# An attention loop with its step order rewritten: scores, outputs, scores, both pairs of maxima, then turned tiles, and maxima 48 blocks ahead instead of 44

**Profiler page.** The page is one execution under the profiler, slowest core; times in us unless marked ns, Lnnn a source line. Parts: engine busy times, 40 slices in busy tenths (PEclk is TensorE's granted clock), DMA queues, the critical chain, the costliest instruction groups (busy, mean ns, idle before and its releaser), DMA issues. The chain is left out here.

```text
span 914.9 us, 14996 instructions
## 1 busy us (share of the span) xinstructions
PE 812.0 (89%) x5027; PEld 544.0 (59%) x5027; DVE 568.3 (62%) x994; ACT 467.4 (51%) x963; POOL 306.0 (33%) x291
## 2 busy tenths in 40 slices
PE   4897799999999999999988984489999999999995
PEld 3693233333333333333323862389999999999994
DVE  3775888887787888888851794545455343443442
ACT  1450277776676776777777364354343333333331
POOL 4564200001201101000822384365465443444432
PEclk9897699999999999999999785599999999999998
DMA  9021300323030221213222583153232222212211
GB/s 255 1 49 30 79 2 22 92 80 78 23 85 21 48 52 33 67 26 87 83 60 71 175 284 132 33 158 76 63 58 40 47 39 40 42 36 46 39 32 19
DMA packets 49234, 61.80 MB, mean 68 GB/s; under 512 B 16708, under 2 KB 43186, under 8 KB 48660
## 3 DMA queue, kind: packets, MB, share of 16 engines
q1 hardware_dynamic: 39688, 46.38, 18.2%
q0 software_dynamic: 8400, 12.12, 7.9%
q10 hardware_dynamic: 1076, 2.36, 1.0%
HBM read 32.73 MB, written 15.46 MB: 53 GB/s over the span
## 5 line engine op out<-in xcount | busy, mean ns | idle before, releaser
L1090 DVE TENSOR_REDUCE negmax<-m_ps 128x2 f32<-128x1024 f32 x256 | 305.9, 1220 | 56.7 <-PE m_ps L1159 56.2
L1058 ACT ACTIVATE probs<-s_ps 128x512 f32<-128x512 f32 x495 | 260.4, 606 | 103.8 <-PE s_ps L1196 103.7
L1196 PE MATMUL s_ps<-stack 56*128 56x512 f32 x495 | 160.7, 476 | 19.3 <-ACT probs L1058 17.1
L1196 PEld LDWEIGHTS s_ps<-stack 56*128 56x128 f32 x495 | 66.1, 186 | 174.0 <-ACT probs L1058 147.4
L1159 PE MATMUL m_ps<-stack 54*128 54x512 f32 x512 | 140.3, 456 | 11.9 <-DMA stack<-parts 5.2
L1210 PE MATMUL o_ps<-probs,v_aug 128*19 128x512 f32 x1024 | 136.7, 606 | 5.5 <-ACT o_sb L1065 4.6
L2041 PE MATMUL gate_bank<-weights,ht_hi 128*128 x630 | 127.1, 296 | 0.4 <-DVE ht_lo L1937 0.4
L2017 PE MATMUL h_ps<-weights,xt_hi 128*128 x525 | 115.4, 350 | 4.6 <-DVE xt_hi L1930 4.6
L1763 ACT CAST ht_hi<-ht_ps 128x384 fp32r<-128x384 f32 x105 | 43.5, 488 | 118.7 <-PE ht_ps L2028 118.7
L1715 POOL DMA_INDIRECT out<-res,ido x35 | 56.9, 1627 | 139.8 <-DVE res L1959 139.4
L2041 PEld LDWEIGHTS gate_bank<-weights,ht_hi 128*128 128x128 f32 x630 | 101.5, 189 | 0.6 <-issue 0.6
(11 more groups left out here) (211 smaller groups left out, 1063.6 us busy)
## 6 DMA issues: line engine op xcount, KB each, us to landing
stack<-parts SPq DMA_DIRECT2D x72, 144.0 KB
w_raw<-in_L_cond_w SPq DMA_DIRECT2D x9, 432.0 KB
w_raw<-in_L_cond_w SPq DMA_DIRECT2D x9, 384.0 KB
xn_scratch<-h SPq DMA_DIRECT2D x16, 192.0 KB, 3.7
x_in<-in_x SPq DMA_DIRECT2D x4, 576.0 KB, 8.9
o_scratch<-o_norm SPq DMA_DIRECT2D x16, 144.0 KB, 2.4
o_in<-o_scratch SPq DMA_DIRECT2D x16, 144.0 KB, 2.4
xr<-in_x SPq DMA_DIRECT2D x16, 144.0 KB, 3.3
```

What stands on the lines that cost most here:

```text
L1058: nc.scalar.activation(probs[:, st % 2, h], score_bank(k), ACT.Exp, scale=SCALE)\
L1090: nc.vector.tensor_reduce(negmax[:, half, first:first + count], m_ps[n % 2][:], AX.X, ALU.max, negate=True)\
L1196: nc.tensor.matmul(score_bank(k), stack[s][r, j, 1, kt // QT, (kt % QT) * P:(kt % QT + 1) * P], stack[s][r, j, 0, half], start=True, stop= ...
```

**Old kernel.**

- median time of 3 runs: 909.79 us (909.27 to 911.1)
- profiled execution: time: 916.75 us
- profiled execution: span on the core: 914.9 us
- TensorE matmuls (PE) busy: 812.0 us, 89%
- VectorE (DVE) busy: 568.3 us, 62%
- ScalarE (ACT) busy: 467.4 us, 51%
- GpSimd (POOL) busy: 306.0 us, 33%
- TensorE busy from 160 to 200 us: 37.05 of 40.00 us
- VectorE busy from 160 to 200 us: 34.44 of 40.00 us
- ScalarE busy from 160 to 200 us: 28.91 of 40.00 us

**Reference program.**

```python
qkv = (h @ w_qkv + b_qkv).reshape(B, N, 3, nh, hd).transpose(2, 0, 3, 1, 4)
q, k, v = (qkv[0], qkv[1], qkv[2])
attn = jax.nn.softmax(jnp.einsum('bhqd,bhkd->bhqk', q, k) * hd ** (-0.5), axis=-1)
o = jnp.einsum('bhqk,bhkd->bhqd', attn, v).transpose(0, 2, 1, 3).reshape(B, N, C)
```

**Patch.** The diff has three parts. On TensorE a step that still has maxima now runs scores, outputs, scores, first maxima, second maxima, then the third item where there is one. In the plan both pairs of maxima come ahead of a rows or out item of the same step; before, that item stood between them. And the maxima run 48 blocks ahead of the steps instead of 44, so two more max items run before the first step, and each rows item comes one step earlier.

```diff
-AHEAD = 44
+AHEAD = 48
 RATE = 4
@@ MaxPlan.__init__
             begun = self.block // BLOCKS
-            self.maxima(items, AHEAD + RATE * t + 2)
+            self.maxima(items, AHEAD + RATE * (t + 1))
             for turn in due:
                 self.turn(items, "rows", turn)
             if st == KT + 2:
                 self.turn(items, "out", 2 * g)
             if st == 2 and g >= 1:
                 self.turn(items, "out", 2 * g - 1)
-            self.maxima(items, AHEAD + RATE * (t + 1))
             due = range(begun, self.block // BLOCKS)
@@ attention, TensorE
                     scores(g, st, 0)
                     if tail:
                         scores(g, st, 1)
-                    for it in items[:1]:
-                        item(*it)
+                        for it in items:
+                            item(*it)
                     if st >= 1:
                         values(g, st - 1)
                     elif g >= 1:
                         values(g - 1, STEPS - 1)
-                    if not tail:
-                        scores(g, st, 1)
-                    for it in items[1:2]:
+                    if tail:
+                        continue
+                    scores(g, st, 1)
+                    unit = UNITS_IN.get(g, {}).get(st)
+                    for it in items[:1]:
                         item(*it)
-                    unit = UNITS_IN.get(g, {}).get(st)
                     if unit is not None:
                         project(unit, slice(0, 4))
-                    for it in items[2:]:
+                    for it in items[1:2]:
                         item(*it)
                     if unit is not None:
                         project(unit, slice(4, len(PRODUCTS)))
+                    for it in items[2:]:
+                        item(*it)
```

**Predicted.** It took a loop of scores, exponentials and outputs to set plain steps, with nothing saturated. Waits of 19 us and 2.4 us at the start, less 0.4 us and some 5 us, gave 16 us slower: 925 us, between 911 and 935.

**Outcome.** The kernel now needs 0.77% more time.

The changed kernel takes 920.76 us (median of 5 runs, 919.31 to 921.77) against 911.1 us for the kernel before on the same chip (909.27 to 915.45): a ratio of 1.0077, 95% interval 1.0049 to 1.0105. It is slower by 0.8%, some 7 us by the ratio; the two medians lie 9.7 us apart.

A forecast was written before the change was run, and what follows sets the result against it.

The forecast's parts named there:

- the sign: Whole kernel: the change makes it slower, chance 0.81; same 0.06, faster 0.13.
- the wait that the prediction named: Steps with a rows or out item: TensorE stands until VectorE has reduced that step's first maxima tile, 1.22 us.
- Rows steps would take about 3.7 us and out steps about 4.1 us, 19 us in all: Steps with a third item: rows 0.9 us above plain, out up from 3.34 us; 13 x 0.87 + 11 x 0.74.
- Plain steps would stay at 2.82 us: Steps without third item: the loop of scores, two exponentials and outputs stays whole, moved maxima fit into 1.84 us.
- Two more reductions before the first step would cost 2.4 us: Start of attention: two more reductions ahead of the first step add 2.4 us.
- Rows that leave a step earlier would save some 5 us of waits on their DMA: Scores' waits for the rows' DMA: earlier rows take, say, 5 us off the 10.3 us.
- for which the prediction had 0.4 us: End of attention: one step without maxima more returns 0.4 us.
- The prediction's 16 us: Whole kernel: the forecast's terms sum to 16 us slower.
- the predicted 925 us: Whole kernel: forecast time 925 us, between 911 and 935 us.

**Why the prediction was right on the sign and the place, and too high in its sum.**

The main cause of the slowdown is the wait that the prediction named. A rows or out item, put directly behind both pairs of maxima, uses the PSUM tile of its own step's first maxima, and TensorE stands 1.03 us until VectorE's 1.22 us reduction is through. A step is taken here from its outputs to the next ones, and called a rows or out step after its third item, a plain step where it has none. The wait makes 12 rows steps 3.68 us instead of 2.83 us and 10 out steps 4.06 us instead of 3.34 us: 12 x 0.85 + 10 x 0.72 = 17.4 us. Plain steps, 2.66 us instead of 2.83 us, give some 11 us of it back. With the reduction cut to half its columns (0.69 us; it leaves out half of the keys) the wait fell to 0.56 us and the rows and out steps by 0.53 us each, while in the order of before the same cut left plain, rows and out steps at 2.83, 2.83 and 3.34 us.

The plan has a share in the price. With the new order on TensorE and the rows or out item put between the two maxima again, the second maxima stood 0.73 us instead of the item; rows and out steps took 3.71 us each, attention 5.1 us less than in the changed kernel, and the whole kernel 1.0001 of the kernel before (0.9971 to 1.003).

Point by point, as the prediction had it:

- **Rows steps would take about 3.7 us and out steps about 4.1 us, 19 us in all.** Measured 3.68 and 4.06 us, 17.4 us. Two fewer such steps carried the full wait than counted, as one of each kind falls into the last steps, where no maxima are left.
- **Plain steps would stay at 2.82 us, since the loop of second scores, two exponentials and outputs is left whole.** This is the step that failed. They fell to 2.66 us; with 66 of them that returns about 66 x 0.17 = 11 us. The loop is whole, but in the kernel before it was not the loop alone that filled the 1.84 us from the second scores (the matmuls of a step's last two heads) to the outputs. ScalarE's rows show it, of the kernel before and then of the changed one:

```profile
200.23 2.06 ACT L1058 ACTIVATE probs<-s_ps 128x512 f32<-128x512 f32 x4 [0.77 <-PE s_ps L1196]
```

```profile
201.10 2.06 ACT L1057 ACTIVATE probs<-s_ps 128x512 f32<-128x512 f32 x4 [0.34 <-PE s_ps L1195]
```

The outputs need the first two of the four exponentials. By its own record the second of them starts at 200.72 us in the kernel before and takes 0.59 us; it is done at 201.31 us, and the outputs begin at 201.54 us, 0.23 us later. In the changed kernel it starts at 201.59 us and is done at 202.18 us, and the outputs begin at 202.24 us, 0.06 us later. The 0.17 us between the two gaps were TensorE's queue: the second matmul of the first scores waited 0.21 us for an exponential, and a pair of maxima stood behind it and ahead of the outputs:

```profile
200.88 0.49 PE L1196 MATMUL s_ps<-stack 56*128 56x512 f32 x1 [0.21 <-ACT probs L1058]
200.88 0.73 PE L1159 MATMUL m_ps<-stack 54*128 54x512 f32 x2
201.54 1.05 PE L1210 MATMUL o_ps<-probs,v_aug 128*19 128x512 f32 x8
```

The two maxima and the outputs start 0.33 us apart there, at 200.88, 201.21 and 201.54 us. The new order has no maxima between the first scores and the outputs, which then start as soon as the exponential is done. With the longer distance of the maxima alone, in the old order, plain steps stayed at 2.83 us; with the new order and the old plan of items they were 2.66 us. So it is the order that gains; that the queue is how it does so is read from these rows.
- **Two more reductions before the first step would cost 2.4 us.** In the changed kernel the first outputs came 1.5 us later; in four kernels with the same distance and other orders or plans they came 0.95 and 0.92 us later and 0.13 and 0.35 us earlier. The term was too high. In the kernel before, the matmuls of the first scores stood 1.36 us for the rows' DMA, and with the longer distance that wait is gone, so the added work partly fills time that was idle.
- **Rows that leave a step earlier would save some 5 us of waits on their DMA.** The 10.3 us of such waits that it started from counts the scores' loads and matmuls apart, some 7 and 3.3 us, and the two overlap: the matmuls stood 1.36, 0.33 and 1.62 us, 3.3 us in all, and the first of these lies ahead of the first outputs. With the distance alone the last 13 steps shortened by 3.0 us and the first steps of a half by 0.4 us; 1.75 us of that is the one step with the wait of 1.62 us, and 0.9 us comes from the maxima ending a step earlier, for which the prediction had 0.4 us. Right in kind, smaller in size. The kernel with the distance alone was faster, 0.9964 of the kernel before (0.9939 to 0.9989). In the changed kernel the new order takes 2.4 of the 3.0 us back in those steps, where the first scores after the last maxima wait 1.1 us for VectorE's last reduction.
- **Not in the sum at all:** projection steps without a third item rose from 4.13 to 4.49 us, 2.2 us over six of them, where the changed order cuts the projection in two around the second maxima. That the cut itself costs this is read from the order of the rows and was not tried alone.

The sum: waits +17.4, plain steps -11, projections +2.2, distance -3.4 and the last steps +2.4 leave about +7.6 us; the profile has +7.16 us from the first outputs to the last. The start adds 1.5 us to that, and the ratio of whole times says some 7 us (9.7 us by the medians). The prediction's 16 us was too high mainly because it gave the new order its price and not its gain of 11 us. That 920.76 us still lies near the predicted 925 us is in part luck, as the terms that it left out or took too large have either sign.

**VectorE's own load is not what decides.** It does the same reductions in either order, and shortening them gained nothing in the order of before. The kernel before takes the work late: after a rows item its four reductions run back to back in this one row, and no matmul of maxima waits for them.

```profile
198.12 4.75 DVE L1090 TENSOR_REDUCE negmax<-m_ps 128x2 f32<-128x1024 f32 x4
```

There the two pairs of maxima lie apart, one behind the first scores and one behind the second, and the outputs between them, so VectorE may run late by most of a reduction. In the new order both pairs come within 0.7 us, the second reduction starts when the first is through, and it ends with no time to spare: the loads for the maxima waited on a reduction 52 times between 112 and 460 us, where before none waited on one. VectorE's rows in a rows step of the changed kernel show what the item waits for:

```profile
197.38 0.19 DVE L1093 TENSOR_REDUCE rowmax<-negmax 128x16 f32<-128x32 f32 x1
...
197.66 2.36 DVE L1089 TENSOR_REDUCE negmax<-m_ps 128x2 f32<-128x1024 f32 x2
...
201.34 2.36 DVE L1089 TENSOR_REDUCE negmax<-m_ps 128x2 f32<-128x1024 f32 x2 [0.83 <-PE m_ps L1158]
```

The folded maxima that the item turns are ready at 197.57 us; the item starts at 198.94 us, when the first of the two reductions behind them is through. What the item itself adds to VectorE (0.27 and 0.28 us for rows, 0.25 and 0.46 us for outputs) delays nothing here, as VectorE then idles 0.83 us until the next maxima. With the item first in its step, off the tile of its own step's maxima, that work does count: the second maxima waited 0.25 us for it, the item 0.34 us for the fold, and rows and out steps took 3.45 and 3.58 us. Mixing the orders, old in the steps with three items and new in all others, moved the wait into the step ahead (3.47 us instead of 2.66 us) and the kernel stayed at 1.0012 of the kernel before (0.9982 to 1.0041).

The Trainium skill bears on both halves of this. Its page "VectorE: DVE Perf Modes", section "The TRN2 errata — SBUF-src ops pay a fixed extra latency per instruction", gives a VectorE instruction that reads PSUM 120 cycles and, without a faster mode, one more for each element of a row at 0.96 GHz. An estimate by that page of the Trainium skill is 1.19 us for 1024 elements and 0.66 us for 512. The traces agree to 5%, with 1.22 us and 0.69 us. The Trainium skill's page "Perfetto Trace Analysis", section "Matmuls", advises that independent groups of matmuls rotate through PSUM banks so that emptying one overlaps the next. The traces agree, and add that the rotation hides only as much as lies between two uses of the same tile: 1.03 us of wait where that is one pair of maxima, and in the rows steps of the kernel before, where an output product lies there too, a single wait of 0.2 us between 112 and 460 us.

One thing stays open: from the last outputs to the end the changed kernel's profile is 3.8 us shorter. The stage between attention and the experts took 95 us at a mean granted clock of 0.68 in the profiles of the kernel before and of the distance alone, 91 us at 0.74 in the changed kernel and with the item first, 95 us at 0.69 with the new order and the short reduction, and 91 us at 0.75 with the old order and the short reduction. It follows neither order, and I count it to neither.

**What to carry to other kernels.**

When items of different kinds share a ring of two tiles, read for each item which one it has to wait for, and how much work lies between that one's matmul and its own; putting an item right behind the one that must be emptied first cost 1.03 us of a 1.22 us emptying here. A loop that "cannot be shortened" should be checked at its joints: compare the end of the producer with the start of the consumer, as a gap that is longer than elsewhere (0.23 us against 0.06 us here) can be an engine's queue and not the loop. Where a change has three parts, run them apart: the smallest part here, four blocks more of distance, gained by itself (0.9964), while the order and the plan lost it again.

**What I had not expected.**

The order of TensorE's queue was worth 6% of a step that a loop through two engines sets: moving one pair of maxima from ahead of the outputs to behind the second scores took a plain step from 2.83 to 2.66 us, with the same instructions. And the verdict on an order hangs on a duration on another engine: with reductions of 1.22 us the changed kernel is slower than the kernel before (attention 392.45 us against 385.29 us), with reductions of 0.69 us it is faster (378.74 us against 387.90 us). The longer distance is in both comparisons; alone, with the long reduction, it was worth 3.6 us, and with the short one it was not tried alone.
